# Up projection on the shared split tokens, routing weights applied to the down output

## The edit

The routing weights no longer multiply the tokens ahead of `up`. They are split in two parts, turned to expert rows (`turn`), and spread over the channels of each expert pair by a matmul with a 0/1 matrix (`share`). `up` reads the same split tokens as `gate`, with its weights split into a high and a low part. `down` makes one PSUM result per expert pair (the middle tile of a pair, which holds rows of both experts, has weights for both, the absent rows zero). VectorE multiplies it with the pair's weights (`weighted`), GpSimd adds the four pairs (`pair_sum`), and `sum` folds the two halves as before. The steps `turn` and `share` take the places of `fwt` in the orders; in the iteration's end the order is `down` of pairs 2 and 3, other work, `sum`. The up and down weights are loaded in pieces.

```diff
-            def fwt_step(c, p):
-
-                pm_free(f"fwt{p}", c)
-                pe.wait_ge(fw_done, c + 1)
+            def turn(c):
+
+                pm_free("turn", c)
+                pe.wait_ge(wt_done, c + 1)
                 for b in range(G):
-                    last = nc.tensor.transpose(pM[:, b * TP:b * TP + T],
-                                               fw[:, b, 2 * p:2 * p + 2].rearrange("p e c -> p (e c)"), ident[0:T, 0:T])
-                last.then_inc(fwt_ps, 1)
-
-
-            def down(c, k):
-
-                pe.wait_ge(hid_done, c * TILES + k + 2)
-                if k == 0 and later(c):
-                    pe.wait_ge(yd_done, c)
-                for n in (k, k + 1):
-                    r0 = 64 * (n % 2)
-                    last = nc.tensor.matmul(pY[r0:r0 + C, 0:GT], w2s[:, n, :], hid[:, n % 4, :],
-                                            start=k == 0, stop=k == TILES - 2, skip_group_check=True)
-                last.then_inc(down_done, 1)
+                    last = nc.tensor.transpose(pM[0:2 * NE, b * TP:b * TP + T],
+                                               wsp[:, b].rearrange("p a e -> p (a e)").bitcast(F), ident[0:T, 0:T])
+                last.then_inc(turn_ps, 1)
+
+            def share_step(c, p):
+
+
+                pm_free(f"share{p}", c, waited="turn" if p == 0 else None)
+                if p == 0:
+                    pe.wait_ge(turn_done, c + 1)
+                last = mm(pM[:, 0:GT], chooser[:, p], shares[:, :, :].rearrange("p b t -> p (b t)"))
+                last.then_inc(share_ps, 1)
+
+
+            def down(c, p):
+
+                pe.wait_ge(hid_done, c * TILES + 3 * p + 3)
+                if p > 0 or later(c):
+                    pe.wait_ge(yd_done, c * NPAIR + p)
+                at = 3 * (p % 2)
+                nc.tensor.matmul(pY[0:C, 0:GT], w2s[:, p, 0], hid[:, at, :], start=True, stop=False,
+                                 skip_group_check=True)
+                nc.tensor.matmul(pY[C:128, 0:GT], w2s[:, p, 3], hid[:, at + 2, :], start=True, stop=False,
+                                 skip_group_check=True)
+                nc.tensor.matmul(pY[:, 0:GT], w2s[:, p, 1:3].rearrange("p a c -> p (a c)"), hid[:, at + 1, :],
+                                 start=False, stop=True, skip_group_check=True).then_inc(down_done, 1)
...
             def up(c, k):
-                if k % 3 == 0:
-                    pe.wait_ge(fwt_done, c * 4 + k // 3 + 1)
+                if k == 0:
+                    pe.wait_ge(kept, c + 1)
                 if k > 0 or later(c):
                     pe.wait_ge(hid_done, c * TILES + k)
-                mm(pU[0:HT_ROWS, 0:GT], wf[:, W3C + k * HT_ROWS:W3C + k * HT_ROWS + HT_ROWS],
-                   fwt[:, k // 3].rearrange("p b t -> p (b t)")).then_inc(u_ps, 1)
+                p, cols = k // 3, slice(k % 3 * HT_ROWS, k % 3 * HT_ROWS + HT_ROWS)
+                tokens_t = xte[:, :, :].rearrange("p b t -> p (b t)")
+                mm(pU[0:HT_ROWS, 0:GT], w3h[:, p, cols], tokens_t, stop=False)
+                mm(pU[0:HT_ROWS, 0:GT], w3l[:, p, cols], tokens_t, start=False).then_inc(u_ps, 1)
 
             def expert_sum(c):
-                pe.wait_ge(yd_done, c + 1)
+                pe.wait_ge(pair_sums, 3 * c + 3)
                 for b in range(G):
-                    last = mm(pG[0:T, b * C:b * C + C], yd[:, b * TP:b * TP + T], fold)
+                    last = mm(pG[0:T, b * C:b * C + C], ysum[:, b * TP:b * TP + T], fold)
                 last.then_inc(o_ps, 1)
...
+            def weighted(c, p):
+
+                dve.wait_ge(down_done, c * NPAIR + p + 1)
+                dve.wait_ge(share_done, c * NPAIR + p + 1)
+                if later(c):
+                    dve.wait_ge(pair_sums, c * 3)
+                V.tensor_tensor(yd[:, p], share[:, p], pY[:, 0:GT], ALU.mult).then_inc(yd_done, 1)
...
-            def router(c):
-
-                pool.wait_ge(wt_done, c + 1)
-                for b in range(G):
-                    last = P.tensor_tensor(fw[:, b], bc(n3["yn"][:, b].rearrange("p (e c) -> p e c", e=1), [T, NE, C]),
-                                           bc(rt[:, 5, b].rearrange("p (e c) -> p e c", c=1), [T, NE, C]), ALU.mult)
-                last.then_inc(fw_done, 1)
+            def pair_sum(c):
+                k = 3 * c
+                pool.wait_ge(yd_done, c * NPAIR + 2)
+                if later(c):
+                    pool.wait_ge(o_ps, c)
+                P.tensor_tensor(ysum[:, :], yd[:, 0], yd[:, 1], ALU.add).then_inc(pair_sums, 1)
+                for p in (2, 3):
+                    pool.wait_ge(yd_done, c * NPAIR + p + 1)
+                    pool.wait_ge(pair_sums, k + p - 1)
+                    P.tensor_tensor(ysum[:, :], ysum[:, :], yd[:, p], ALU.add).then_inc(pair_sums, 1)
...
```

The ends of the two orders that fix where the new waits fall:

```diff
 TENSOR_ORDER = (
...
-    ("gate", 3, 11), ("mt2", 1, 1), ("up", 3, 11), ("st2", 1, 1), ("down", 3, 8), ("down", 3, 10), ("av2", 1, 1),
+    ("gate", 3, 11), ("mt2", 1, 1), ("up", 3, 11), ("st2", 1, 1), ("down", 3, 2), ("down", 3, 3), ("av2", 1, 1),
     ("xt1", -1), ("s2", 1, 2), ("sum", 3),
...
 VECTOR_ORDER = (
...
-    ("mt2", 1, 1), ("hidden", 3, 11), ("compare", 2), ("top2", 2), ("s2", 1, 2), ("sum", 3),
+    ("mt2", 1, 1), ("hidden", 3, 11), ("weighted", 3, 2), ("compare", 2), ("weighted", 3, 3), ("top2", 2), ("s2", 1, 2), ("sum", 3),
```

More of the change, by code:

```diff
@@ L63 @@
     ("queries", 0, 0), ("proj1a", 1), ("queries", 0, 1), ("mt2", 2, 2), ("proj1b", 1), ("queries", 0, 2),
[1 row of a table removed]
[1 row of a table added]
     ("gate", 3, 0), ("up", 3, 0), ("values1", 0), ("mt1", 0, 0), ("s2", 2, 3), ("gate", 3, 1), ("st1", 0, 0, 0),
[2 rows of a table removed]
[2 rows of a table added]
     ("st1", 0, 1, 0), ("st2", 2, 3), ("st1", 0, 1, 1), ("position", 0), ("av1", 0, 1), ("gate", 3, 4), ("av2", 2, 3),
     ("s1", 0, 2, 0), ("s1", 0, 2, 1), ("xt2", 1), ("up", 3, 4), ("gate", 3, 5), ("p2a", 1), ("mt1", 0, 2), ("yt2", 2),
[1 row of a table removed]
[1 row of a table added]
     ("proj2a", 2), ("up", 3, 6), ("s1", 0, 3, 0), ("proj2b", 2), ("s1", 0, 3, 1), ("gate", 3, 7), ("up", 3, 7),
     ("patch", -1, 0), ("rst", 1, 0), ("mt1", 0, 3), ("patch", -1, 1), ("rst", 1, 1), ("st1", 0, 3, 0), ("rst", 1, 2),
-    ("st1", 0, 3, 1), ("gate", 3, 8), ("patch", -1, 2), ("s2", 1, 0), ("patch", -1, 3), ("av1", 0, 3), ("down", 3, 4),
[1 row of a table removed]
+    ("st1", 0, 3, 1), ("gate", 3, 8), ("patch", -1, 2), ("s2", 1, 0), ("patch", -1, 3), ("av1", 0, 3), ("down", 3, 1),
[1 row of a table added]
     ("up", 3, 9), ("av2", 1, 0), ("xt3", 2), ("gate", 3, 10), ("s2", 1, 1), ("logits", 2), ("up", 3, 10),
[1 row of a table removed]
[1 row of a table added]
     ("xt1", -1), ("s2", 1, 2), ("sum", 3),
@@ L80 @@
     ("xt1", 0), ("queries", 0, 0), ("proj1a", 1), ("queries", 0, 1), ("queries", 0, 2), ("queries", 0, 3),
-    ("st2", 2, 2), ("fwt", 3, 0), ("fwt", 3, 1), ("av2", 2, 2), ("tile", 3, 0), ("values1", 0), ("tile", 3, 1),
-    ("st1", 0, 0), ("fwt", 3, 2), ("tile", 3, 2), ("av1", 0, 0), ("fwt", 3, 3), ("ln2_out", 1), ("tile", 3, 3),
+    ("st2", 2, 2), ("turn", 3), ("share", 3, 0), ("share", 3, 1), ("av2", 2, 2), ("tile", 3, 0), ("values1", 0), ("tile", 3, 1),
+    ("st1", 0, 0), ("share", 3, 2), ("tile", 3, 2), ("av1", 0, 0), ("share", 3, 3), ("ln2_out", 1), ("tile", 3, 3),
     ("st2", 2, 3), ("st1", 0, 1), ("av1", 0, 1), ("tile", 3, 4), ("position", 0), ("av2", 2, 3), ("xt2", 1),
@@ L86 @@
     ("embed", -1), ("av1", 0, 3), ("tile", 3, 9), ("rms_out", 2), ("tokens", -1), ("st2", 1, 0), ("av2", 1, 0),
-    ("xt3", 2), ("tile", 3, 10), ("router", 2), ("tile", 3, 11), ("ln1_out", -1), ("st2", 1, 1), ("sum", 3),
+    ("xt3", 2), ("tile", 3, 10), ("router", 2), ("tile", 3, 11), ("ln1_out", -1), ("st2", 1, 1),
     ("av2", 1, 1),
@@ L95 @@
     ("mx1", 0, 2), ("hidden", 3, 4), ("gated", 3, 5), ("mt1", 0, 2), ("p2a", 1), ("yt2", 2), ("hidden", 3, 5),
-    ("p2b", 1), ("gated", 3, 6), ("hidden", 3, 6), ("proj2b", 2), ("s1", 0, 3), ("mx1", 0, 3), ("gated", 3, 7),
-    ("mt1", 0, 3), ("rms", 2), ("hidden", 3, 7), ("s2", 1, 0), ("mx2", 1, 0), ("gated", 3, 8), ("hidden", 3, 8),
+    ("p2b", 1), ("gated", 3, 6), ("hidden", 3, 6), ("proj2b", 2), ("weighted", 3, 0), ("s1", 0, 3), ("mx1", 0, 3), ("gated", 3, 7),
+    ("mt1", 0, 3), ("rms", 2), ("hidden", 3, 7), ("s2", 1, 0), ("mx2", 1, 0), ("gated", 3, 8), ("hidden", 3, 8), ("weighted", 3, 1),
     ("gated", 3, 9), ("mt2", 1, 0), ("yt1", 0), ("mixture", 0), ("hidden", 3, 9), ("ln1", -1), ("s2", 1, 1),
     ("logits", 2), ("gated", 3, 10), ("mx2", 1, 1), ("hidden", 3, 10), ("probabilities", 2), ("gated", 3, 11),
-    ("mt2", 1, 1), ("hidden", 3, 11), ("compare", 2), ("top2", 2), ("s2", 1, 2), ("sum", 3),
+    ("mt2", 1, 1), ("hidden", 3, 11), ("weighted", 3, 2), ("compare", 2), ("weighted", 3, 3), ("top2", 2), ("s2", 1, 2), ("sum", 3),
 )
@@ L118 @@
     "xt1": (("logits", -3), ("tokens", 0)),
-    "values1": (("fwt1", -3), ("proj1b", -1), ("xt1", 0)),
```

(101 more changed lines are left out.)

15 lines of the change are left out of this document (7 added, 8 removed), and 10 rows, old and new, of the table TENSOR_ORDER.

## What the kernel has to compute

```python
flat = _rmsnorm(x, ln2_w).reshape(-1, Cx)
probs = jax.nn.softmax(flat @ router_w.T, axis=-1)
tp, ti = jax.lax.top_k(probs, TOPK)
tp = tp / (jnp.sum(tp, axis=-1, keepdims=True) + 1e-09)
weights = jnp.sum(tp[..., None] * jax.nn.one_hot(ti, NE, dtype=flat.dtype), axis=1)
out = jnp.zeros_like(flat)
for e in range(NE):
    hh = jax.nn.silu(flat @ w1[e].T) * (flat @ w3[e].T)
    out = out + weights[:, e:e + 1] * (hh @ w2[e].T)
return x + out.reshape(Bx, Tx, Cx)
```

## Where the time went without the edit

| | before |
|---|---|
| median of 3 runs | 637.46 us (633.61 to 650.09) |
| span of the profiled execution, first to last instruction | 653.1 us |
| PE busy | 528.9 us (81%) |
| VectorE (DVE) busy | 324.2 us (50%) |
| ScalarE (ACT) busy | 246.5 us (38%) |
| GpSimd (POOL) busy | 181.0 us (28%) |
| mean granted TensorE clock, share of full | 0.764 |
| chain that ended last, by engine | PE 60%, issue 11%, DVE 10%, POOL 9%, ACT 6%, DMA 2% |

### One profiled run, no edit

The page is one execution under the profiler, slowest core; times in us unless marked ns, Lnnn a source line. Parts: engine busy times, 40 slices in busy tenths (PEclk is TensorE's granted clock), DMA queues, the critical chain, the costliest instruction groups (busy, mean ns, idle before and its releaser), DMA issues.

```text
span 653.1 us, 10633 instructions
## 1 busy us (share of the span) xinstructions
PE 528.9 (81%) x3672; PEld 328.8 (50%) x3672; DVE 324.2 (50%) x1031; ACT 246.5 (38%) x596; POOL 181.0 (28%) x469
## 2 busy tenths in 40 slices
PE   0536836957896999899988998999899989879584
PEld 0224325525745664576456645674576656544342
DVE  2432132235238543855488548433853576556442
ACT  0222223444344433535355544333633525423131
POOL 8130012121045104340435225203330423432300
PEclk9955865676585569958999997569855897979588
DMA  8620140060014000060006000500000000000000
GB/s 213 198 45 2 29 97 2 1 125 2 1 28 98 2 2 2 1 132 2 1 1 131 0 0 12 120 0 0 0 5 1 2 2 5 2 5 2 3 3 5
DMA packets 8039, 20.89 MB, mean 32 GB/s; under 512 B 3151, under 2 KB 3279, under 8 KB 7873
## 3 DMA queue, kind: packets, MB, share of 16 engines
q1 hardware_dynamic: 8000, 20.40, 14.2%
HBM read 19.72 MB, written 0.68 MB: 31 GB/s over the span
## 4 chain that ended last, share of the span: by engine, by line
PE 60%; issue 11%; DVE 10%; POOL 9%; ACT 6%; DMA 2%; SPq 0%; POOLq 0%; DVEq 0%; ACTq 0%
PE pS L386 11%; PE pM L429 9%; PE pU L386 8%; PE pM L386 8%; PE pG L386 7%; PE pY L670 3%; PE pM L658 3%; DMA xs<-in_x 2%; POOL fw L1257 2%; PE pM L461 2%; PE pS L526 2%; ACT ln_yn L731 2%; DVE nm L928 1%; PE pT L596 1%; PE pT L611 1%
## 5 line engine op out<-in xcount | busy, mean ns | idle before, releaser
L386 PE MATMUL pU<-fwt,wf 128*114 128x336 f32 x192 | 93.5, 576 | 1.2 <-DVE hid L1104 0.9
L429 PE MATMUL pM<-xs,wp 128*64 128x328 f32 x208 | 69.7, 755 | 17.1 <-DMA xs<-in_x 16.9
L1096 DVE SCALAR_TENSOR_TENSOR gb<-th,pG 114x336 f32<-114x336 f32 x96 | 47.9, 499 | 52.9 <-ACT th L861 52.5
L861 ACT ACTIVATE th<-pG 114x336 f32<-114x336 f32 x96 | 43.1, 449 | 80.7 <-PE pG L386 80.6
L1104 DVE TENSOR_TENSOR hid<-gb,pU 114x336 f32<-114x336 f32 x96 | 48.1, 501 | 48.6 <-PE pU L386 41.3
L386 PE MATMUL pG<-xte,wh 128*114 128x336 f32 x96 | 49.8, 519 | 5.1 <-DVE gb L1096 4.9
L928 DVE TENSOR_REDUCE nm<-pS 83x8 f32<-83x664 f32 x32 | 27.0, 843 | 45.2 <-PE pS L386 45.1
L1200 POOL TENSOR_TENSOR ln_a<-ln_y 83x4 f32<-83x4 f32 (+1 forms) x48 | 10.8, 225 | 136.5 <-DVE ln_y L910 134.0
L1257 POOL TENSOR_TENSOR fw<-rms_yn,rt 83x512 f32<-83x512 f32 x32 | 32.3, 1038 | 40.0 <-DVE rt L1091 40.0
L670 PE MATMUL pY<-hid,w2s 114*64 114x336 f32 x192 | 41.4, 528 | 0.0
L928 DVE TENSOR_REDUCE nm<-pT 83x4 f32<-83x332 f32 x32 | 15.9, 496 | 46.2 <-PE pT L611 46.0
(11 more groups left out here) (197 smaller groups left out, 1100.5 us busy)
## 6 DMA issues: line engine op xcount, KB each, us to landing
xs<-in_x SPq DMA_DIRECT2D x8, 1000.0 KB, 8.6
xs<-in_x SPq DMA_DIRECT2D x8, 999.0 KB, 12.0
ws<-in_w_split SPq DMA_DIRECT2D x1, 1088.0 KB, 15.3
wf<-in_w_full SPq DMA_DIRECT2D x1, 812.0 KB, 16.5
out<-ot SPq DMA_DIRECT2D x8, 83.0 KB
cs<-in_consts SPq DMA_DIRECT2D x1, 518.0 KB, 3.6
wp<-in_w_patch SPq DMA_DIRECT2D x1, 416.0 KB, 5.1
w2s<-in_w SPq DMA_DIRECT2D x1, 342.0 KB
```

What stands on the lines that cost most here:

```text
L386: return nc.tensor.matmul(o, l, r, start=start, stop=stop)
L429: last = nc.tensor.matmul(pM[r0:r0 + C, 0:G * NP], wp[:, m, :], xs[:, :, 2 * m:2 * m + SW * (NP - 1) + 1:SW], start=m < 2, stop=m >= PAIRS ...
L861: nc.scalar.activation(th[:, :], pG[0:HT_ROWS, 0:GT], ACT.Tanh, scale=0.5).then_inc(th_done, 1)
L1096: V.scalar_tensor_tensor(gb[:, k % 2, :], th[:, :], 1.0, pG[0:HT_ROWS, 0:GT], ALU.add, ALU.mult).then_inc(gb_done, 1)
```

## Timing with the edit

Change in run time: +12.9%.

The changed kernel takes 710.66 us (707.45 to 712.86, 4 runs) against 635.59 us (633.61 to 650.09, 4 runs): by these medians 1.118 times as long, 75 us slower. The ratio on record counts only fast runs, those within 1.5% of the fastest of their kernel, while every median here counts all runs; it is 1.1286, with a 95% interval of 1.119 to 1.1381. The launches listed here give at most 1.125 (712.86 against 633.61 us), so the ratio's exact size is open and its direction is not.

A forecast was written before the change was run, and what follows sets the result against it. TensorE was taken to set the pace. 40 us saved in up, less 14 for down and 16 for waits, gives 10 us, taken as 12 with the shorter drain: 625 us, range 605 to 644 us.

The forecast's parts named there:

- a little saved in the drain: At the kernel's end: a shorter drain, raising the predicted saving from 10 to 12 us.
- takes off 0.42 us 96 times, about 40 us: Up projection on TensorE: each of 96 products falls from 0.97 to 0.55 us as two split-weight matmuls.
- The down projection: 14 us: Down on TensorE: an expert pair needs two slots instead of one and a half, 64 slots in all, 14 us more.
- The waits: 16 us: Each iteration's end: last down and sum wait for VectorE's products and GpSimd's adds, 2 us per chunk, 16 over eight.
- Even terms: On TensorE: four groups of transposes against one turn and four share matmuls, counted as no gain or loss.
- The stated danger: Iteration's end: waits reach 5 us per chunk, each followed by a lower clock, giving 650 us; slower by over 2%: 0.19.
- The busy share: TensorE 81% busy, 64.4 of 67.0 us in one stretch: shortening its stream saves that length unless a wait replaces it.

## Looking back

### Why the prediction was wrong

I forecast 625 us: 40 us saved in up, 14 us lost in down, 16 us lost to new waits, and a little saved in the drain. The kernel went from 635.6 to 710.7 us. The main cause is that TensorE, with a shorter up, was granted a lower clock.

**The main cause: the granted clock.** The step that failed is the first one, "takes off 0.42 us 96 times, about 40 us". It priced a split up product (0.40 us at the high clock, 0.70 at the low one) with the mix of clocks of the kernel before, as if the mix would stay. In the kernel before, with only the up projection split, the time rose to 678.3 us against 627.3 in the same launches: not 40 us less but 51 more. TensorE's mean clock was 0.663 to 0.694 in these launches, against 0.735 to 0.830 without the split, and the down products, of which nothing was changed, went from 41.4 to 51.1 us in the traces. In the changed kernel the clock was 0.657 in its trace, against 0.764 in that of before, and up's own busy time came out at 90.9 us after 93.5. Giving TensorE pure extra work in the changed kernel shows the same from the other side: with every up product issued twice, up was busy for 160.4 us, the clock rose to 0.725, and the kernel took 705.4 us, no more than the changed kernel's 710.7. With up put back to one float32 product in the changed kernel, the longer up gave 688.7 us at a clock of 0.742.

The Trainium skill, "TensorE: Matmul & The Clock Gate" (Part 1), says that the throttled level is the default and that activity releases it, and knows two levels, 1.2 and 2.4 GHz. This case agrees in the levels: stretches at 1.00 and at 0.50, half of it, stand in the traces (318 to 322 and 366 to 370 us of the changed kernel). In the kernel before, the attention and expert stage of one iteration takes 29.3 us at 1.00, and 37 to 42 us at the mixes of both, 0.62 to 0.69. The case also shows that an engine that the profile shows busy can be at the low level most of the time: 40.34 busy us of 41.00 at a mean of 0.54, in the changed kernel. These runs show that fuller work raised the clock; they don't show what exactly the chip counts.

**The down projection: 14 us.** The size was about right at the clock of before: the new form alone, in the kernel before, cost 16.5 us (649.1 against 632.6, with an interval that reaches from a gain of 4 to a loss of 43 us), and down was busy for 18.1 us longer (59.5 against 41.4). In the changed kernel, without products and adds, the new form took 18 to 23 us more than the old one, and down was busy for 27.5 us longer (77.9 against 50.4) at mean clocks of 0.664 and 0.687.

**The waits: 16 us.** The place was right. As idle time the size was right where up is float32: TensorE idles there 5.5 us ahead of the last down products and 10.6 us ahead of the sums, 16.1 us in all. In the changed kernel it is 5.5 and 3.2 us, presumably because its products, slower at the low clock, cover the rest. What the step missed is again the clock. With the four pairs added in one bank, without the products, the adds and their waits (and so without the routing weights), the changed kernel took 690.1 us, 18 to 21 us less. In four of its five launches span times clock is 466 to 468 us, as in the changed kernel (465 to 469 us), so the gain came as a higher clock: 0.675 to 0.680 against 0.657 to 0.665. The fifth took 700.4 us at 0.664. Why the clock differs stays open: no run takes the waits away and leaves the rest.

**Even terms.** The four groups of transposes against one turn and four share matmuls were counted as even, and are in busy time: 23.3 us before, 4.7 + 18.2 us after.

**Put together.** From before to after, by runs that add one thing at a time: 635.6 us before; 667.1 with the split up and the turned and spread weights; 690.1 with the new form of down; 710.7 with products and adds. That is 31 + 23 + 21 us. These runs come from different launches; each taken against before in its own launches gives 40 + 18 + 18 us, so the shares are known to some 10 us. The parts don't add up in another order (up split alone cost 51 us, and as the last step 14 to 22, from the float32 up at 688.7 to 710.7). Forecast were 40 us less, 14 more and 16 more: 71 to 80 us of the miss of 86 are up, 4 to 9 the form, 2 to 5 the rest.

**The stated danger** was waits of 5 us per chunk and a lower clock after each, 650 us. The waits came to 1.1 us per chunk in the changed kernel and to 2 us with the float32 up, and the greatest loss, 51 us, came with up alone split in the kernel before, where down and its waits were those of before. In the four steady iterations of the changed kernel idle time rose by only 4.3 us of 31.3. So the waits for down were not the main cause. The second half of the danger is not ruled out, though, as the single falls of the clock mostly follow a pause of TensorE. Between 210 and 472 us the clock falls from 1.00 seven times in the trace of the changed kernel, each time shortly after TensorE had paused; in the kernel before it falls five times, four of them so, and once, at 235 us, with TensorE busy all the time in the six microseconds before. Also, with the float32 up in the changed kernel, it fell to 0.50 about 1 us after a wait of 3 us for the sum. No run tells a shorter stream from the pauses between its pieces.

**The busy share** was the reading that misled. I took 81% (64.4 of 67.0 us in one stretch) as proof that removed work is removed time. It is 81% in both kernels. The Trainium skill, "Perfetto Trace Analysis" (Identifying the Most-Contended Engine), calls matmul busy time a bad measure of headroom since matmuls are pipelined; this case agrees with the warning, by another way: the busy time grew by 48.0 us (528.9 to 576.9) while the granted clock time of the whole span fell by 33 us (653.1 x 0.764 = 499 us to 708.6 x 0.657 = 466 us).

### What to carry to other kernels

Where the clock row of a profile moves between both levels, price TensorE's work in clock time and in time, and ask what the change will do to the clock; a shorter stream can come back at a lower clock, here 0.657 for 0.764. Before trusting a saving on TensorE, make that one edit alone, and try the opposite too: where issuing the work twice costs nothing, as here, the clock decides more than the work. Compare spans times mean clock first, as here 499 and 466 us hinted in one line that the work had shrunk.

### What the runs showed that was not expected

192 more matmuls, with 69.5 us more busy time in up, did not lengthen the changed kernel (705.4 against 710.7 us, in different launches).

One and the same program moves far with the clock: within one set of launches the kernel before took 614.26 us at a mean clock of 0.830 and 673.05 us at 0.735. Taking out the products, adds and waits shortened the changed kernel by 18 to 21 us and left its granted clock time at 466 us.
